# Split operands for one more expert, the first gated experts by halves, and the block quantised weights' column work moved

## The chip, the cores and the metric

The kernel runs on one core of one Trainium2 chip. The metric is the device time of one execution in microseconds. The kernel before took 137.42 us (median of 3 runs, 137.28 to 137.87).

## The reference, cut to what matters

Two layers over `x` (4 x 256 tokens of 128 values). Each layer is a gated attention step and a gated feed forward step. The change lies in the first layer's feed forward step, a mixture of 8 experts with the two best chosen per token, and in when a part of the second layer's weights is prepared:

```python
logits = tokens @ router_w.T
topv, topi = jax.lax.top_k(logits, K)              # K = 2 of E = 8
w = jax.nn.softmax(topv, axis=-1)
gate = jnp.zeros((T, n_experts)).at[jnp.arange(T)[:, None], topi].add(w)
for e in range(n_experts):
    h = jax.nn.gelu(tokens @ w1[e].T, approximate=False)   # 128 -> 256
    y = h @ w2[e].T                                        # 256 -> 128
    out = out + gate[:, e:e + 1] * y
...
def lpbq_dequant(w):                  # second layer: gate, up and down weights
    wb = w.reshape(O, I // BLOCK, BLOCK)               # BLOCK = 32
    s = jnp.maximum(jnp.max(jnp.abs(wb), axis=-1, keepdims=True) / qmax, 1e-12)
    wq = jnp.clip(jnp.round(wb / s), -qmax - 1.0, qmax) * s
```

The inputs are float32, and the later quantisation of activations makes exactness matter, so every product is done in full float32.

## The kernel before, in words

Every engine has its program written out in order, with semaphores between them. The 1024 tokens are worked in two halves of 512 columns. All experts are computed for all tokens. The work of the experts is cut into 32 units: expert `e`, half `h` of the tokens, chunk `c` of the 256 hidden values. `UNIT[p]` says what unit `p` is, by the table `ORDER`.

For a unit, TensorE (PE) does `z_unit`: three float32r passes of 512 columns (high weights x high tokens L1421, low x high L1423, high x low L1426) into one of four banks. ScalarE (ACT) does the `gelu` (L573) out of the bank into `ge`. From unit 8 (`GATED`) on, VectorE (DVE) multiplies by the expert's gates (`gate_unit`, L1005) into `hm`. Then PE does the second product `y_unit`, which sums into bank 2 (half 0) or bank 3 (half 1). There are two ways for it:

- native: one float32 product (L1472), which the profile shows as two passes. This is for the experts in `NATIVE`.
- in split operands: ACT copies `hm` to a float32r high part (`high`, L579), DVE subtracts to get the low part (`low`, L1011), and PE does three float32r passes (L1323, L1324, and after a wait on the low part L1329). For this the second half of the expert's weights must be split as well: `high_weights` on ACT (L527) and `low_weights` on GpSimd (POOL, L433) take 512 columns for such an expert and 256 for a native one.

In the loop over `p` from 8 to 31, PE does `y_unit(p)` and then `z_unit(p + 4)`; DVE does `gate_unit(p + 1)`, then `low(p)` where unit `p` is split; ACT does `high(p)`, then `gelu(p + 2)`. Four buffers of each kind go round. The gates of a unit pair come as a broadcast row from memory (`rows_at`, four slots in `q_exp` and `q_soft`), which SyncE's queue (SP) requests.

Into the same loop other work is put at fixed `p`: the values of the quantised weights (`weight_values`, DVE L837), their nine transposes in three groups (`weight_columns`, PE L1483, each followed by two copies on ACT, L596 and L597, and a subtraction on POOL, `low_columns` L470), and the gates of experts 0 and 1 (L1018, L1021, L1026). Behind the unit 27, DVE adds the sum of half 0 (`experts_sum`, L1032). PE turns it to tokens (L1489), DVE takes its statistics (L1055, L767, L769), POOL raises the variance to -0.5 (L420, the fifth such instruction, behind the three `low_columns` in POOL's order), and DVE's `q_values` (L1068) waits for that and for PE's query products (L1554).

Of the kernel before, what the change touches and what calls it, by code (L numbers as in the profile page):

```python
# [7 lines left out]
TOKENS = BATCH * SEQ  # L8
HALVES = 2
HT = TOKENS // HALVES  # L10
# [3 lines left out]
EXPERTS = 8  # L14
FC = 2
# [24 lines left out]
def build(nc, x, packa, packb, rows, experts, lpbq, gates, out):  # L40
# [11 lines left out]
    with ctx:  # L52
# [3 lines left out]
        def sem(name):  # L56
            return ctx.enter_context(nc.semaphore(name))
# [126 lines left out]
        late_rows = [t[:, :, :].rearrange("p t d -> p (t d)") for t in (xn, x4)]  # L184
# [14 lines left out]
        def third(t, dt=None):  # L199
# [67 lines left out]
        late_in = [sem(f"late_in{e}") for e in range(2)]  # L267
# [5 lines left out]
        rows_in = [sem(f"rows_in{k}") for k in range(4)]  # L273
        we_high, we_split, z_ready = map(sem, ("we_high", "we_split", "z_ready"))
        gelu_done, gated, hi_done, lo_done, y_done = map(
            sem, ("gelu_done", "gated", "hi_done", "lo_done", "y_done"))
# [25 lines left out]
        FIRST = HALVES * FC  # L302
        LATE = 2
        GATED = LATE * FIRST
        NATIVE = (0, 1, 2, EXPERTS - 2, EXPERTS - 1)
        LAST = UNITS - 2 * FIRST
        ORDER = [0, 1, 4, 5, 2, 3] + list(range(6, LAST))
        ORDER += [LAST + e * FIRST + h * FC + c for h in range(HALVES) for e in range(2) for c in range(FC)]
        UNIT = [(u // FIRST, (u // FC) % HALVES, u % FC) for u in ORDER]
        RING = 4  # L310

# [3 lines left out]
        def split(e):  # L315
            return e not in NATIVE

# [9 lines left out]
        PAIRS = [UNIT[p][:2] for p in range(GATED, UNITS, FC)]  # L327

        def rows_at(k):

            return half(gate_rows[k % RING // HALVES], k % HALVES)
# [14 lines left out]
        def half(t, h):  # L346
            return t[:, h * HT:(h + 1) * HT]
# [22 lines left out]
        @block.sync  # L370
        def _(sp):
            xv = x.rearrange("b (t p) d -> p (b t) d", p=128)
            sp.dma_start(pa[:, :], packa).then_inc(pa_in, 16)
            sp.dma_start(xin[:, 0:TILES, :], xv[:, 0:TILES, :]).then_inc(x_in[0], 16)
            sp.dma_start(xin[:, TILES:, :], xv[:, TILES:, :]).then_inc(x_in[1], 16)
            sp.dma_start(pb[:, :], packb).then_inc(pb_in, 16)
            for k in range(2):
                part = slice(k * EXPERTS * 256, (k + 1) * EXPERTS * 256)
                sp.dma_start(wexp[:, part], experts[:, part]).then_inc(exp_in[k], 16)
            sp.dma_start(wq4[:, :, :], lpbq).then_inc(lpbq_in, 16)  # L380
            at = ROW["bq1"]
            sp.dma_start(bq_rows[:, :], rows[0:1, at:at + D].broadcast_to([128, D])).then_inc(bias_in, 16)
            for h in range(HALVES):
                sp.wait_ge(gateT_ready[h], 1)
                sp.dma_start(half(gates, h), half(gateT, h)).then_inc(gates_out[h], 16)
                sp.wait_ge(gates_out[h], 16)
                e = PAIRS[h][0]
                sp.dma_start(rows_at(h), half(gates, h)[e:e + 1, :].broadcast_to([128, HT])).then_inc(rows_in[h], 16)
            for k in range(HALVES, len(PAIRS)):
                e, h = PAIRS[k]  # L390
                if k >= RING:
                    sp.wait_ge(gated, (k - RING + 1) * FC)
                sp.dma_start(rows_at(k), half(gates, h)[e:e + 1, :].broadcast_to([128, HT]))\
                    .then_inc(rows_in[k % RING], 16)
                if k == RING - 1:
                    for late in range(LATE):
                        sp.dma_start(late_rows[late], gates[late:late + 1, :].broadcast_to([128, TOKENS]))\
                            .then_inc(late_in[late], 16)
            for n, k in enumerate(PARTS):
                sp.wait_ge(res_ready, n + 1)  # L400
                sp.dma_start(out[:, k], res[:, k]).then_inc(out_done, 16)
            sp.wait_ge(out_done, 16 * len(PARTS))
# [104 lines left out]
        def _(act):  # L507

            def evac(dst, src, ready, n, done):
                act.wait_ge(ready, n)  # L510
                act.activation(dst, src, ACT.Copy).then_inc(done, 1)  # L511
# [63 lines left out]
            def high(p):  # L575
                act.wait_ge(gated, p - GATED + 1)
                if slot_user(p) is not None:
                    act.wait_ge(y_done, slot_user(p) + 1)
                act.activation(h_hi[p % NB][:, :], hm[p % NB][:, :], ACT.Copy).then_inc(hi_done, 1)  # L579
# [9 lines left out]
            def first_expert(h):  # L589
                evac(half(y0, h), bank[h][:, :], y_done, ORDER.index(FC * h + FC - 1) + 1, y0_ready)  # L590

            def weight_columns(c):
                act.wait_ge(wT_mm, c + 1)
                src = bank[c % 2][:, 0:IC * D].rearrange("p (c d) -> p c d", d=D)
                k = slice(IC * c, IC * c + IC)
                act.activation(wT_hi[:, k, :], src, ACT.Copy)  # L596
                act.activation(wT[:, k, :], src, ACT.Copy).then_inc(wT_ready, 1)  # L597
# [26 lines left out]
            for p in range(GATED, UNITS):  # L624
                if split(UNIT[p][0]):
                    high(p)
                if GATED + NB <= p + 2 < UNITS:
                    gelu(p + 2)
                if p in (20, 22, 24):
                    weight_columns((p - 20) // 2)  # L630
                if p == 19:
                    evac(wqc[:, :], bank[1][:, 0:D], wqc_mm, 1, wqc_ready)
            act.wait_ge(pb_in, 16)
# [101 lines left out]
        def _(dve):  # L735
# [98 lines left out]
            def weight_values():  # L834

                dve.wait_ge(wb_scale, 1)
                dve.tensor_tensor(blocks(wb_i), wb_n[:, :, :], over_block(wb_s), ALU.mult).then_inc(wb_ready, 1)  # L837
# [157 lines left out]
            def gate_unit(p):  # L995
                k = pair_of(p)
                dve.wait_ge(gelu_done, p + 1)
                if UNIT[p][2] == 0:
                    dve.wait_ge(rows_in[k % RING], 16 * (k // RING + 1))
                if p >= GATED + NB:  # L1000
                    if split(UNIT[p - NB][0]):
                        dve.wait_ge(hi_done, split_count(p - NB))
                    else:
                        dve.wait_ge(y_done, p - NB + 1)
                dve.tensor_tensor(hm[p % NB][:, :], ge[p % NB][:, :], rows_at(k), ALU.mult).then_inc(gated, 1)  # L1005
# [22 lines left out]
            def experts_sum(h):  # L1028
# [2 lines left out]
                dve.wait_ge(late_gated, LATE * HALVES + h + 1)  # L1031
                dve.tensor_tensor(half(yT, h), bank[2 + h][:, :], half(y0, h), ALU.add).then_inc(yT_ready, 1)  # L1032

            gate_unit(GATED)
            for p in range(GATED, UNITS):
                if p + 1 < UNITS:
                    gate_unit(p + 1)
                if split(UNIT[p][0]):
                    low(p)
                if p == 11:  # L1040
                    weight_values()
                elif p in (13, 14):
                    late_gate(1, p - 13)
                elif p in (16, 17):
                    late_gate(0, p - 16)
                elif p in (19, 20):
                    late_sum(p - 19)
                elif p == UNITS - 4:
                    experts_sum(0)
# [233 lines left out]
            for n in range(WHOLE, IC * HALVES):  # L1283
                c, h = n // HALVES, n % HALVES
# [11 lines left out]
        def _(pe):  # L1296
# [178 lines left out]
            def weight_columns(c):  # L1475
                pe.wait_ge(wb_ready, 1)
                pe.wait_ge(late_gated, HALVES)
                if c >= 2:
                    pe.wait_ge(wT_ready, c - 1)
                if c == 1:  # L1480
                    pe.wait_ge(wqc_ready, 1)
                for k in range(IC):
                    last = pe.transpose(bank[c % 2][:, k * D:(k + 1) * D], wb_i[:, IC * c + k, :], ident[:, :])  # L1483
                last.then_inc(wT_mm, 1)
# [41 lines left out]
            for p in range(GATED, UNITS):  # L1526
                if p == UNITS - 3:
                    experts_to_tokens(0)
                y_unit(p)
                if p + NB < UNITS:  # L1530
                    z_unit(p + NB)
                if p == 16:
                    pe.wait_ge(centre_ready, 1)
                    pe.wait_ge(late_gated, HALVES)
                    mm(bank[1][:, 0:D], centre[:, :], B("wqT"), start=True, stop=True).then_inc(wqc_mm, 1)
                if p in (17, 19, 21):
                    weight_columns((p - 17) // 2)

            def key_products(k):

# [109 lines left out]
            for n in range(IC * HALVES):  # L1650
                c, h = n // HALVES, n % HALVES
                w = 2 * IC + c
                pe.wait_ge((ohi_dve, ohi_ready)[h], c + 1)
                for m in (range(1), range(1, len(PARTS)))[h]:
                    dst, k = part_bank(m), PARTS[m]
# [41 lines left out]
```

## Time and profile before

| what | value |
|---|---|
| median of 3 runs | 137.42 us |
| the profiled execution | 137.44 us |
| its span, first to last instruction | 135.6 us |
| PE busy | 112.7 us (83%) |
| DVE busy | 112.6 us (83%) |
| ACT busy | 82.5 us (61%) |
| POOL busy | 38.1 us (28%) |
| mean granted TensorE clock | 0.947 |

The span leaves 1.8 us of the execution outside it. A PE instruction's duration in the timeline overlaps the next one's, since matmuls are pipelined; what a pass costs is the distance from its start to the next start, which is what the chain of waits shows. The expert units take the stretch from 19.85 to 75.46 us of the span.

### The profile page before, as it was taken

How to read it: one execution, taken by the hardware profiler on the slowest of the kernel's cores; microseconds unless marked ns; L12 is line 12 of the kernel's file. 1: busy time of each engine (PE TensorE's matmuls, PEld its weight loads, DVE VectorE, ACT ScalarE, POOL GpSimd, SP SyncE). 2: the span in 40 equal slices, each digit the busy share in tenths (PEclk: the TensorE clock that was granted, in tenths of full speed). 3: DMA queues.
4: the chain of work that ended last, by engine and by line, in shares of the span. 5: the costliest groups of instructions: out<-in, count | busy, mean ns of one | idle time of the engine just before them, and what ended most of it. 6: DMA issues, size and time to landing. Idle time of an engine off the chain costs nothing.

```text
span 135.6 us, 1958 instructions
## 1 busy us (share of the span) xinstructions
PE 112.7 (83%) x590; PEld 81.7 (60%) x590; DVE 112.6 (83%) x329; ACT 82.5 (61%) x159; POOL 38.1 (28%) x59
## 2 busy tenths in 40 slices
PE   6999989999999999999999999785999400059990
PEld 4587767466565788877665768664778200036670
DVE  5798988799419999999949698879788998799872
ACT  3344294917755658787636124249888999970730
POOL 1017402230359920059400292633011030100000
PEclk9999999999999999999999999999999985556998
DMA  4998000000248722333000000000000000000004
GB/s 117 301 408 321 3 0 0 0 0 5 82 166 320 274 73 94 64 99 80 0 5 0 0 0 2 0 0 7 0 0 0 0 2 0 0 0 0 5 0 155
DMA packets 4413, 8.76 MB, mean 65 GB/s; under 512 B 417, under 2 KB 1825, under 8 KB 4146
## 3 DMA queue, kind: packets, MB, share of 16 engines
q1 hardware_dynamic: 4400, 8.62, 18.8%
q8 instruction: 5, 0.08, 0.2%
q14 instruction: 6, 0.05, 0.1%
q10 hardware_dynamic: 2, 0.00, 0.0%
HBM read 8.07 MB, written 0.56 MB: 64 GB/s over the span
## 4 chain that ended last, share of the span: by engine, by line
PE 55%; DVE 23%; issue 9%; ACT 6%; POOL 4%; DVEq 0%; POOLq 0%
PE bank L1472 8%; PE bank L1421 6%; PE bank L1423 5%; PE bank L1426 5%; PE bank L1452 4%; PE bank L1303 3%; DVE amax_u L1167 3%; DVE amax_g L1167 3%; PE bank L1329 3%; PE bank L1324 2%; PE bank L1323 2%; POOL q_soft L493 2%; PE bank L1657 2%; DVE hidden L1212 2%; DVE nx L1217 2%
## 5 line engine op out<-in xcount | busy, mean ns | idle before, releaser
L1303 PE MATMUL bank<-zero 128*128 128x256 f16 x112 | 18.3, 316 | 14.9 <-ACT ng L717 13.6
L573 ACT ACTIVATE hidden<-bank 128x512 f32<-128x512 f32 x32 | 18.4, 592 | 12.3 <-PE bank L1426 11.1
L1303 PEld LDWEIGHTS bank<-zero 128*128 128x128 f16 x112 | 12.3, 113 | 18.5 <-ACT ng L717 14.0
L1421 PE MATMUL bank<-xhi,we_hi 128*128 128x512 f32 x32 | 17.1, 533 | 0.0
L1005 DVE TENSOR_TENSOR hidden<-hidden,q_exp 128x512 f32<-128x512 f32 x12 | 10.1, 868 | 4.8 <-DMA q_exp<-gates 2.9
L420 POOL TENSOR_TENSOR rstd<-var,neg_half 128x4 f32<-128x4 f32 x7 | 7.1, 1015 | 20.5 <-DVE var L769 20.5
L1423 PE MATMUL bank<-xhi,we_lo 128*128 128x512 f32 x32 | 12.6, 394 | 0.0
L1426 PE MATMUL bank<-xlo,we_hi 128*128 128x512 f32 x32 | 12.0, 395 | 0.0
L1472 PE MATMUL bank<-hidden,wexp 128*128 128x512 f32 x24 | 11.9, 592 | 0.0
L433 POOL TENSOR_TENSOR we_lo<-wexp,we_hi 128x256 fp32r<-128x256 f32 (+1 forms) x8 | 8.0, 1007 | 11.8 <-DVE gate L940 8.6
L579 ACT ACTIVATE high_parts<-hidden 128x512 fp32r<-128x512 f32 x12 | 7.6, 634 | 4.4 <-DVE hidden L1005 4.3
L470 POOL TENSOR_TENSOR wT_lo<-wT,wT_hi 128x384 fp32r<-128x384 f32 x3 | 7.0, 2351 | 11.1 <-ACT wT L597 11.1
L1005 DVE TENSOR_TENSOR hidden<-hidden,q_soft 128x512 f32<-128x512 f32 x12 | 8.6, 718 | 0.9 <-ACT hidden L573 0.9
L1011 DVE TENSOR_TENSOR low_parts<-hidden,high_parts 128x512 fp32r<-128x512 f32 x12 | 9.0, 753 | 0.1
L1423 PEld LDWEIGHTS bank<-xhi,we_lo 128*128 128x128 f32 x32 | 6.1, 189 | 3.1 <-issue 2.4
L1421 PEld LDWEIGHTS bank<-xhi,we_hi 128*128 128x128 f32 x32 | 6.1, 189 | 3.0 <-issue 2.4
L1452 PE MATMUL bank<-hidden,wexp 128*128 128x512 f32 x16 | 7.6, 597 | 0.3 <-ACT y L511 0.3
L1426 PEld LDWEIGHTS bank<-xlo,we_hi 128*128 128x128 f32 x32 | 6.0, 188 | 1.4
L511 ACT ACTIVATE hidden<-bank 128x512 f32<-128x512 f32 x4 | 2.4, 597 | 5.9 <-PE bank L1593 4.4
L1472 PEld LDWEIGHTS bank<-hidden,wexp 128*128 128x128 f32 x24 | 4.4, 189 | 1.8 <-issue 0.7
L1329 PE MATMUL bank<-low_parts,we_hi 128*128 128x512 f32 x12 | 5.2, 435 | 0.0
L728 ACT ACTIVATE wexp<-stream,mul_o 128x512 int16<-128x512 f32 x3 | 2.1, 712 | 4.8 <-DVE mul_o L1155 4.8
(277 smaller groups left out, 293.8 us busy)
## 6 DMA issues: line engine op xcount, KB each, us to landing
wexp<-in_experts SPq DMA_DIRECT2D x2, 1024.0 KB, 8.2
q_exp<-gates SPq DMA_DIRECT2D x6, 256.0 KB, 3.2
q_soft<-gates SPq DMA_DIRECT2D x6, 256.0 KB, 3.3
wq<-in_lpbq SPq DMA_DIRECT2D x1, 576.0 KB, 10.2
stream<-in_x SPq DMA_DIRECT2D x2, 256.0 KB, 3.9
xn<-gates SPq DMA_DIRECT2D x1, 512.0 KB, 6.6
x<-gates SPq DMA_DIRECT2D x1, 512.0 KB, 7.3
pa<-in_packa SPq DMA_DIRECT2D x1, 325.0 KB, 3.1
```

Source lines behind the costliest of these rows:

```text
L433: pool.tensor_tensor(w_lo[e][:, cols], raw(e)[:, cols], w_hi[e][:, cols].bitcast(f32), ALU.subtract)\
L573: act.activation(ge[p % NB][:, :], bank[4 + p % NB][:, :], ACT.Gelu).then_inc(gelu_done, 1)
L1005: dve.tensor_tensor(hm[p % NB][:, :], ge[p % NB][:, :], rows_at(k), ALU.mult).then_inc(gated, 1)
L1011: dve.tensor_tensor(h_lo[p % NB][:, :], hm[p % NB][:, :], h_hi[p % NB][:, :].bitcast(f32), ALU.subtract).then_inc(lo_done, 1)
L1167: largest = dve.tensor_reduce(amax[k][:, n:n + 1], bank[n][:, :], X, ALU.max, apply_absolute_value=True)
L1303: mm(bank[b][:, 0:256], zero16[:, 0:128], zero16[:, 0:256], start=True, stop=True)
L1329: return mm(dst, whi, xl, start=False, stop=stop)
L1421: mm(out_, w_hi[e][:, k], half(xhi, h), start=True, stop=False)
L1423: mm(out_, w_lo[e][:, k], half(xhi, h), start=False, stop=False)
L1426: mm(out_, w_hi[e][:, k], half(xlo, h), start=False, stop=True).then_inc(z_ready, 1)
L1452: mm(bank[h][:, :], raw(e)[:, k], ge[p % NB][:, :], start=c == 0, stop=c == FC - 1).then_inc(y_done, 1)
L1472: last = mm(bank[2 + h][:, :], raw(e)[:, k], hm[p % NB][:, :], start=start, stop=stop)
```

## The change

It has four parts. Expert 6 leaves `NATIVE`: its four units (24, 25, 28, 29) are in split operands. Experts 2 and 3 are ordered by halves: units 8 to 15 were expert 2 half 0, expert 2 half 1, expert 3 half 0, expert 3 half 1, and now are expert 2 half 0, expert 3 half 0, expert 2 half 1, expert 3 half 1; the gate rows are requested to match. `weight_values` stands ahead of the first `gate_unit` instead of in iteration 11. And `weight_columns` stands three units further on, on PE at 20, 22, 24 (was 17, 19, 21) and on ACT at 23, 25, 27 (was 20, 22, 24).

```diff
-        NATIVE = (0, 1, 2, EXPERTS - 2, EXPERTS - 1)
+        NATIVE = (0, 1, LATE, EXPERTS - 1)
         LAST = UNITS - 2 * FIRST
-        ORDER = [0, 1, 4, 5, 2, 3] + list(range(6, LAST))
-        ORDER += [LAST + e * FIRST + h * FC + c for h in range(HALVES) for e in range(2) for c in range(FC)]
+
+        def by_halves(first):
+            return [first + e * FIRST + h * FC + c for h in range(HALVES) for e in range(2) for c in range(FC)]
+
+        ORDER = by_halves(0) + by_halves(GATED) + list(range(2 * GATED, LAST)) + by_halves(LAST)
...
-                e = PAIRS[h][0]
-                sp.dma_start(rows_at(h), half(gates, h)[e:e + 1, :].broadcast_to([128, HT])).then_inc(rows_in[h], 16)
+                for k in range(LATE * h, LATE * h + LATE):
+                    e = PAIRS[k][0]
+                    sp.dma_start(rows_at(k), half(gates, h)[e:e + 1, :].broadcast_to([128, HT]))\
+                        .then_inc(rows_in[k], 16)
+            for late in range(LATE):
+                sp.dma_start(late_rows[late], gates[late:late + 1, :].broadcast_to([128, TOKENS]))\
+                    .then_inc(late_in[late], 16)
...
-                if p in (20, 22, 24):
-                    weight_columns((p - 20) // 2)
+                if p in (23, 25, 27):
+                    weight_columns((p - 23) // 2)
...
+            weight_values()
             gate_unit(GATED)
             for p in range(GATED, UNITS):
+                if p == GATED + FIRST - 1:
+                    low(p)
                 if p + 1 < UNITS:
                     gate_unit(p + 1)
-                if split(UNIT[p][0]):
+                if split(UNIT[p][0]) and p != GATED + FIRST - 1:
                     low(p)
-                if p == 11:
-                    weight_values()
-                elif p in (13, 14):
+                if p in (13, 14):
                     late_gate(1, p - 13)
...
-                if p in (17, 19, 21):
-                    weight_columns((p - 17) // 2)
+                if p in (20, 22, 24):
+                    weight_columns((p - 20) // 2)
```

The line numbers of the changed kernel are 3 or 4 higher: its L1008 is L1005 of before, L1014 is L1011, L1327, L1328 and L1333 are L1323, L1324 and L1329, L1476 is L1472, L1487 is L1483.

On DVE, from the last instruction of the gates of half 1 on, before:

```order
L940 TENSOR_TENSOR gate<-top1,top2 128x32
L1005 TENSOR_TENSOR hidden<-hidden,q_exp 128x512 x4
L1005 TENSOR_TENSOR hidden<-hidden,q_soft 128x512
L837 TENSOR_TENSOR wb_i<-ng,wb_s 128x1152
L1005 TENSOR_TENSOR hidden<-hidden,q_soft 128x512
L1011 TENSOR_TENSOR low_parts<-hidden,high_parts 128x512
L1005 TENSOR_TENSOR hidden<-hidden,q_soft 128x512
L1011 TENSOR_TENSOR low_parts<-hidden,high_parts 128x512
L1021 TENSOR_TENSOR x4T<-bank0,x4 128x512
```

The same place now, where `wb_i` is the weights' values and the four `q_exp` rows are units 8 to 11:

```order
L943 TENSOR_TENSOR gate<-top1,top2 128x32
L840 TENSOR_TENSOR wb_i<-ng,wb_s 128x1152
L1008 TENSOR_TENSOR hidden<-hidden,q_exp 128x512 x4
L1014 TENSOR_TENSOR low_parts<-hidden,high_parts 128x512 x2
L1008 TENSOR_TENSOR hidden<-hidden,q_soft 128x512 x3
L1024 TENSOR_TENSOR x4T<-bank0,x4 128x512
```

The weights' values moved ahead of unit 8, and the first two low parts (units 10 and 11) stand ahead of the gate of unit 12.

On PE, from the last `z_unit` but two (unit 29, bank 5) to the end of the units, before:

```order
L1426 MATMUL bank5<-xlo,we_hi 128x512
L1472 MATMUL bank2<-hidden,wexp 128x512
L1421 MATMUL bank6<-xhi,we_hi 128x512
L1423 MATMUL bank6<-xhi,we_lo 128x512
L1426 MATMUL bank6<-xlo,we_hi 128x512
L1472 MATMUL bank2<-hidden,wexp 128x512
L1421 MATMUL bank7<-xhi,we_hi 128x512
L1423 MATMUL bank7<-xhi,we_lo 128x512
L1426 MATMUL bank7<-xlo,we_hi 128x512
L1472 MATMUL bank3<-hidden,wexp 128x512
L1489 MATMUL bank4<-ident,xT 128x128 x4
L1472 MATMUL bank3<-hidden,wexp 128x512 x3
```

The same place now, from unit 31's first products (bank 7) on:

```order
L1425 MATMUL bank7<-xhi,we_hi 128x512
L1427 MATMUL bank7<-xhi,we_lo 128x512
L1430 MATMUL bank7<-xlo,we_hi 128x512
L1327 MATMUL bank3<-high_parts,we_hi 128x512
L1328 MATMUL bank3<-high_parts,we_lo 128x512
L1333 MATMUL bank3<-low_parts,we_hi 128x512
L1493 MATMUL bank4<-ident,xT 128x128 x4
L1327 MATMUL bank3<-high_parts,we_hi 128x512
L1328 MATMUL bank3<-high_parts,we_lo 128x512
L1333 MATMUL bank3<-low_parts,we_hi 128x512
L1476 MATMUL bank3<-hidden,wexp 128x512 x2
```

Units 28 and 29, on either side of the four transposes, are three passes each in place of one native product.

On DVE, from the gates of units 27 to 29 to the statistics of half 0, before:

```order
L1005 TENSOR_TENSOR hidden<-hidden,q_exp 128x512 x3
L1005 TENSOR_TENSOR hidden<-hidden,q_soft 128x512 x2
L1032 TENSOR_TENSOR xT<-bank2,y0 128x512
L1005 TENSOR_TENSOR hidden<-hidden,q_soft 128x512 x2
L1055 BN_STATS stats<-bank4 128x6 x4
```

The same place now, from the gate of unit 27 on:

```order
L1008 TENSOR_TENSOR hidden<-hidden,q_exp 128x512
L1008 TENSOR_TENSOR hidden<-hidden,q_soft 128x512 x2
L1014 TENSOR_TENSOR low_parts<-hidden,high_parts 128x512
L1035 TENSOR_TENSOR xT<-bank2,y0 128x512
L1008 TENSOR_TENSOR hidden<-hidden,q_soft 128x512
L1014 TENSOR_TENSOR low_parts<-hidden,high_parts 128x512
L1008 TENSOR_TENSOR hidden<-hidden,q_soft 128x512
L1059 BN_STATS stats<-bank4 128x6 x4
```

One low part (unit 28) now stands ahead of the sum of half 0, and one (unit 29) between it and the statistics.

## Rows read from the trace of the kernel before

**Rows 1.** The page: the granted clock in 40 slices.

```profile
PEclk9999999999999999999999999999999985556998
```

**Rows 2.** Chain that ended last: start, us, what.

```profile
39.24 0.86 PE bank L1472 x2
...
61.15 0.30 PE bank L1329
...
62.15 0.33 PE bank L1483 x3
...
64.34 0.33 PE bank L1329
...
65.37 0.86 PE bank L1472 x2
66.23 0.23 PE bank L1421
...
70.89 0.23 PE bank L1421
...
72.45 0.44 PE bank L1489 x4
...
75.46 0.91 PE bank L1554 x8
...
76.49 1.13 DVE q_exp L1068 x4
```

**Rows 3.** Timeline of DVE: start, us, instruction, and idle time before with its releaser.

```profile
36.55 1.29 DVE L1005 TENSOR_TENSOR hidden<-hidden,q_exp 128x512 f32<-128x512 f32 x2 [1.88 <-ACT hidden L573]
40.76 1.93 DVE L1005 TENSOR_TENSOR hidden<-hidden,q_exp 128x512 f32<-128x512 f32 x2 [2.92 <-DMA q_exp<-gates]
...
43.23 1.37 DVE L837 TENSOR_TENSOR wb_i<-ng,wb_s 128x1152 f32<-128x1152 int16 x1
...
61.41 0.68 DVE L1011 TENSOR_TENSOR low_parts<-hidden,high_parts 128x512 fp32r<-128x512 f32 x1
62.02 0.68 DVE L1005 TENSOR_TENSOR hidden<-hidden,q_exp 128x512 f32<-128x512 f32 x1
62.75 1.37 DVE L1011 TENSOR_TENSOR low_parts<-hidden,high_parts 128x512 fp32r<-128x512 f32 x1
64.04 3.51 DVE L1005 TENSOR_TENSOR hidden<-hidden,q_exp 128x512 f32<-128x512 f32 x3
...
69.15 0.69 DVE L1005 TENSOR_TENSOR hidden<-hidden,q_soft 128x512 f32<-128x512 f32 x1 [0.86 <-ACT hidden L573]
...
72.92 0.89 DVE L1055 BATCH_NORM_STATS2 stats<-bank 128x6 f32<-128x128 f32 x4
```

**Rows 4.** Timeline of POOL, the same columns.

```profile
59.04 4.54 POOL L470 TENSOR_TENSOR wT_lo<-wT,wT_hi 128x384 fp32r<-128x384 f32 x1 [10.74 <-ACT wT L597]
...
65.35 1.05 POOL L470 TENSOR_TENSOR wT_lo<-wT,wT_hi 128x384 fp32r<-128x384 f32 x1 [0.35 <-ACT wT L597]
74.51 1.01 POOL L420 TENSOR_TENSOR rstd<-var,neg_half 128x4 f32<-128x4 f32 x1 [8.10 <-DVE var L769]
```

**Rows 5.** Timeline of ACT, the same columns.

```profile
36.90 0.61 ACT L527 ACTIVATE we_hi<-wexp 128x512 fp32r<-128x512 f32 x1
38.58 1.29 ACT L573 ACTIVATE hidden<-bank 128x512 f32<-128x512 f32 x2 [1.06 <-PE bank L1426]
39.77 0.71 ACT L527 ACTIVATE we_hi<-wexp 128x256 fp32r<-128x256 f32 x2
...
58.09 0.49 ACT L596 ACTIVATE wT_hi<-bank 128x384 fp32r<-128x384 f32 x1
...
62.08 0.64 ACT L579 ACTIVATE high_parts<-hidden 128x512 fp32r<-128x512 f32 x1
...
68.52 0.60 ACT L573 ACTIVATE hidden<-bank 128x512 f32<-128x512 f32 x1 [0.95 <-PE bank L1426]
```

**Rows 6.** The tile low_parts, its DVE instructions: ns min/median/max, first and last start.

```profile
L1011 DVE TENSOR_TENSOR low_parts<-hidden,high_parts x12: 674/676/1371, 45.1 to 62.7; 128x512 fp32r<-128x512 f32 x12
```

More of the change, by code:

```diff
@@ L386, in _ @@
                 sp.wait_ge(gates_out[h], 16)
-                e = PAIRS[h][0]
-                sp.dma_start(rows_at(h), half(gates, h)[e:e + 1, :].broadcast_to([128, HT])).then_inc(rows_in[h], 16)
-            for k in range(HALVES, len(PAIRS)):
+                for k in range(LATE * h, LATE * h + LATE):
[5 more added lines that the diff above has]
+                    .then_inc(late_in[late], 16)
+            for k in range(RING, len(PAIRS)):
                 e, h = PAIRS[k]
-                if k >= RING:
-                    sp.wait_ge(gated, (k - RING + 1) * FC)
+                sp.wait_ge(gated, (k - RING + 1) * FC)
                 sp.dma_start(rows_at(k), half(gates, h)[e:e + 1, :].broadcast_to([128, HT]))\
                     .then_inc(rows_in[k % RING], 16)
[L395 to L398, printed above, removed]
             for n, k in enumerate(PARTS):
```

## The prediction

> **What bounds the kernel now.** I read the chain of waits over the expert units first. From 61 to 76 us every step of it is PE, one pass behind the other: a pass of 512 columns costs 0.23 us, a native second product 0.86, three transposes of the weights 0.33 [rows 2]. The clock is at full speed there [rows 1], the higher of its two levels, 2.4 GHz. From unit 24 to unit 27 one unit costs (70.89 - 66.23) / 3 = 1.55 us, so three passes cost 1.55 - 0.86 = 0.70 (0.69 to 0.70, by the rounding). PE is the bound of the whole stretch, and only work taken off it, or a wait of it, changes its length.
>
> Then the DVE timeline, because DVE feeds PE the low parts. From 43.2 to 69 us it is without a pause worth naming, and has lost 1.88 us on ACT and 2.92 us on the gates' transfer before that [rows 3]. It is as full as PE is, but not in front of it: two L1329 passes, the ones that wait for DVE's low part, cost 0.30 and 0.33 us in place of 0.23 [rows 2]. Those 0.17 us are all that PE waits for it.
>
> Behind the units the chain goes from PE's last product (ends 75.46) through the query products (0.91) to DVE's L1068 at 76.49 [rows 2]. Beside it a second path ends only slightly earlier: the statistics of half 0 start at 72.92 [rows 3], POOL's power starts at 74.51 and takes 1.01 [rows 4], so it is done at 75.52. L1068 needs both. The second path has 76.49 - 75.52 = 0.97 us of room. What comes after L1068 is a serial chain that the change doesn't touch; it moves with it.
>
> **The change part by part.**
>
> Expert 6 in split operands, on PE: 4 units, each 0.86 - 0.70 = 0.16 less. 4 x 0.16 = 0.64 us off the bound. All four lie on the path, two before the unit 27 and two behind it.
>
> The same on ACT and POOL, in preparation: `high_weights(6)` takes 512 columns in place of 256. On ACT that is 0.61 against 0.71 / 2 = 0.36, so 0.25 more; behind it ACT was idle until the next bank was done, and a pair of gelus before it starts at 38.58 [rows 5], so it costs nothing, and 0.25 us of one gelu if that idle time were gone. PE would still not feel it, since it comes back to that buffer four units later. On POOL it is 256 more columns, less than the 1.05 us that 384 columns take alone [rows 4], and what is queued behind it (small preparations) is needed from 75 us on.
>
> The same on DVE and ACT, in the units: 4 more `high` (0.64 each [rows 5]) and 4 more `low` (0.68 each, 0.61 from start to start, 61.41 to 62.02 [rows 3]). DVE gets 4 x 0.6 = 2.4 us more work in the last eight units. There it idled for 0.86 us before one gate [rows 3] and for as much about each of the others; 8 units of 1.55 = 12.4 us held 8 gates and one sum = 5.4 us. It has the room; the question is the order of the last few (below).
>
> Experts 2 and 3 by halves: no PE instruction is added or taken. Unit 10 is now of half 0, whose gates are requested directly behind the first row, so DVE can do gates 10 and 11 in the 2.92 us in which it waited for the transfer. That and `weight_values` ahead of unit 8 put DVE ahead by 1.2 + 1.37 = 2.6 us, less what it must wait for ACT. The price of the moved values: 1.37 us [rows 3] into an idle stretch of 1.88 us that ends at 36.55. Bound below 0; bound above, if POOL's weight splitting takes part of it, one such instruction of about 1.05: then gate 8 starts 0.5 late. PE takes unit 8 at 39.24 [rows 2], 2 us after gate 8's old end (36.55 + 0.68), so still nothing. Low part 11 stands ahead of gate 12 now, and waits for ACT: gelu pair from 38.58, then 0.61 + 0.36 of weights from 39.77, then high(10), gelu 12, high(11): 40.74 + 0.55 + 0.5 + 0.6 = 42.4. Gate 12 follows at 43.0. PE takes unit 10 at 39.24 + 2 x 1.55 = 42.35, unit 11 after 0.70 + 0.44 (four transposes of the residual) + 0.70 at 44.2, unit 12 as much later at 46.0. Nothing. What this part gives is the 0.17 us of PE waits, since DVE is now ahead where they were. 0 to 0.17; I take 0.17.
>
> The weight columns three units further on: PE has the same nine transposes, one group now behind unit 28's first product. No sum changes. But each group has a POOL instruction behind it (L470), and behind the third one POOL's power of the statistics.
>
> Walk through the end. PE before started unit 24 at 65.37. Now it is 65.37 - 0.33 (third group of transposes not yet done) - 0.17 = 64.87. Then 0.70 (y24), 0.70 (z28), 0.33, 0.70 (y25), 0.70 (z29): 68.0; 0.86 + 0.70 + 0.86: unit 27 ends at 70.42, against 70.89. Then z31 0.70, y28 0.70, transposes 0.44, y29 0.70, two native 1.72: 74.68, against 75.46. That is the whole gain, 0.78 to 0.81.
>
> ACT: gelu 29 from 68.04; the copies of the columns follow 0.50 later and take 0.74 to the next instruction, so high(28) starts at 69.3 and low(28) 0.67 later (62.08 to 62.75 [rows 3, 5]) at 69.96. POOL's third L470 starts at 69.5 (59.04 - 58.09 = 0.95 after the first copy starts [rows 4, 5]). Here lies the collision. In the trace DVE ran the one from 62.75 in 1.37 us and the next three in 3.51, while POOL did its three L470, the last until 66.4 [rows 3, 4]; the third of those three began after that and had the median's 0.68 [rows 6], so the two before it took (3.51 - 0.68) / 2 = 1.4 each. POOL's instruction alone took 1.05. A DVE instruction that starts while POOL has begun waits for the rest of it: 70.55 - 69.96 = 0.6. So low(28) ends at 71.2, the sum of half 0 at 71.8, just as PE wants it (71.82 + 0.1), gate 30 at 72.35, low(29) at 72.95 plus 0.1, where PE wants it at 72.7 (PE loses 0.3: 74.95), gate 31 at 73.6. The statistics start at 73.6 instead of 72.92. POOL's power then starts 74.51 - 72.92 = 1.59 later at 75.2 and is done at 76.2, and L1068 starts at 76.25 against 76.49: gain 0.24. Without the collision the statistics start at 73.0, the power is done at 75.6, PE's query products at 74.68 + 0.91 = 75.6, and L1068 starts at 75.7: gain 0.8.
>
> So the bounds of the gain are 0.24 and 0.81. The nearest rows (three of three DVE instructions stretched) speak for the collision; how much of POOL's 1.05 us overlaps hangs on tenths of a microsecond, so I take 0.35. The profiled execution took 137.44 and the median is 137.42, so the sum can be made on either: 137.42 - 0.35 = 137.07, rounded 137.1.
>
> The Trainium skill, page "SBUF — State Buffer", section "Who interferes with whom", says that a VectorE instruction with two SBUF inputs and a GpSimd one that reads SBUF exclude each other for a whole instruction, and that who issues first decides. The three long rows agree with that. The first L470 doesn't: it took 4.54 us from 59.04 on, although DVE instructions ended every 0.6 us [rows 4]; it got through only where DVE paused, at 62.7. By this rule of the Trainium skill it would have had its turn after at most 0.68 us. By the rule the third L470 costs DVE 0.6 once (gain 0.24); by the row it may instead never get in.
>
> **The rivals.**
>
> A: no collision, or one that hits an instruction with room. DVE is then late nowhere and PE gives the whole sum. For it: POOL may start some tenths earlier, and gate 31 has 1 us of room. Against it: DVE's order has six instructions in a row behind low(28). Gain 0.8, 136.6.
>
> B, slower: POOL is shut out. Its third L470 starts after low(28) has the port and stays out while DVE runs on without a pause, as the first did for 4.54 us; the power, which stands behind it on POOL, starts late. Place: POOL's L470 at 69.5 and its L420 behind it. DVE runs from 69.96 to the variance at 74.5; then 0.9 for the rest of L470, with a pause to wait for (the sum of half 1 from 74.7 to 75.3), then the power 1.0: done at about 77.2, L1068 at 77.3, 0.8 late, 138.2. If the statistics, which read banks, let POOL in, it is nothing. It decides from the point where the statistics or POOL's start are 0.9 us later than in the trace. Against it: DVE pauses between gate 29 (starts 0.63 behind gelu 29, as 69.15 does behind 68.52 [rows 3, 5], so it ends at 69.35) and low(28) at 69.96, and POOL's start falls into that pause.
>
> C: no gain to speak of: the second path is the bound with gate 31, low(29) and the statistics each a little later than walked (0.25 in all), 137.4. For it: the path has only 0.97 us of room and takes two low parts (1.2) into it. Against it: DVE had idle time before its gates there (0.86 before one [rows 3]), and the low part of unit 28 fills a part of it.
>
> **How the numbers follow.** Forecast (0.1 to 0.6 gained, 136.8 to 137.3): 0.50. A: 0.27. C: 0.14. B: 0.09. A measurement of this kernel tells 0.5% from no change, 0.69 us: faster is below 136.73, slower above 138.1. A falls below that in most of its cases and the forecast in none: faster 0.26. B reaches above in most: slower 0.07. Same 0.67. The range takes A's 136.5 in and goes to 137.6 for C and the nearest part of B; it leaves out B and the edges.
>
> **What would show it.** PE's second products of units 24, 25, 28 and 29 as three passes of 0.23 (L1327, L1328, L1333), and no L1333 longer than 0.24 from 45 to 65 us. DVE's gates 10 and 11 before 40.8 us, with the wait for the gates' transfer gone. The last native product ending 0.5 to 0.8 earlier than 75.46. The DVE instruction behind 69.5 us at 1.2 us or more, L1059 starting between 73.0 and 73.7, and L1072 at 75.7 (A), 76.2 (forecast) or 77.3 (B), with POOL as its releaser in the last two. It is wrong if PE waits for a low part of units 10 to 23, if the products' gain is not 0.16 each, or if something behind L1072 moves by more than 0.1 against it.

## The result and the profile after

The changed kernel takes 136.91 us (median of 20 runs), the kernel before beside it 137.46. The ratio is 0.9963, with a 95% interval of 0.9947 to 0.9979: 0.51 us faster (0.29 to 0.73). Forecast was 0.35, by the collision case. Every comparison here is of fast runs; of the twelve executions of "low part 29 first" below, one took 196.08 us at a granted clock of 0.565 and is left out.

The spans of the two profiles say 0.8 (135.6 to 134.8), and that is misleading. The chain of waits of the changed kernel (start, us, what):

```profile
38.83 0.86 PE bank L1476 x2
...
64.45 0.24 PE bank L1327
...
65.84 0.33 PE bank L1487 x3
66.17 0.23 PE bank L1327
...
69.12 0.87 PE bank L1476 x2
70.19 0.33 issue
70.56 0.56 issue
71.12 0.68 DVE hidden L1008
71.80 0.61 DVE low_parts L1014
72.45 0.50 PE bank L1333
72.95 1.72 PE bank L1476 x4
74.67 0.91 PE bank L1558 x8
75.69 1.13 DVE q_exp L1072 x4
```

Unit 8's product, where the changed part begins on PE, starts at 38.83 against 39.24 [rows 2]: 0.41 us are won before any changed instruction of PE. A second profile of the changed kernel (below) has unit 8 where the kernel before has it, at 39.14 against 39.08 in PE's timeline. So these 0.4 us are a difference between executions. What makes it isn't shown; it isn't the input's arrival, since DVE's first statistics of it start at 4.71 here, at 4.67 in the second profile and at 4.98 before. I therefore compare by one stretch, from the start of unit 8's product in PE's timeline to the start of DVE's L1068 (L1072 after). It is 76.49 - 39.08 = 37.41 us before and 75.69 - 38.67 = 37.02 after: 0.39 won, in keeping with the ratio. Behind it both profiles have 59.1 us. Without this correction the profile would have spoken for rival A (L1072 at 75.7).

Where it came from, by the same chain. Unit 8 to unit 24 takes 64.45 - 38.83 = 25.62 us against 65.37 - 39.24 = 26.13 [rows 2]; 0.33 of the 0.51 is the third group of transposes, which now comes later, and 0.18 the two waits. From unit 24 to the end of unit 27 everything is as walked: (69.12 + 0.87) - 64.45 = 5.54 against 5.55. Then, in place of 4.26 to the end of the units, 4.68: the low part of unit 29 came late. DVE and POOL there (start, us, instruction, idle time before):

```profile
68.24 0.69 DVE L1008 TENSOR_TENSOR hidden<-hidden,q_soft 128x512 f32<-128x512 f32 x1 [0.64 <-ACT hidden L576]
69.52 1.08 DVE L1014 TENSOR_TENSOR low_parts<-hidden,high_parts 128x512 fp32r<-128x512 f32 x1 [0.59 <-ACT high_parts L582]
70.52 0.68 DVE L1035 TENSOR_TENSOR xT<-bank,y 128x512 f32<-128x512 f32 x1
71.12 0.68 DVE L1008 TENSOR_TENSOR hidden<-hidden,q_soft 128x512 f32<-128x512 f32 x1
71.72 0.68 DVE L1014 TENSOR_TENSOR low_parts<-hidden,high_parts 128x512 fp32r<-128x512 f32 x1
...
72.92 0.88 DVE L1059 BATCH_NORM_STATS2 stats<-bank 128x6 f32<-128x128 f32 x4
```

```profile
69.05 1.00 POOL L473 TENSOR_TENSOR wT_lo<-wT,wT_hi 128x384 fp32r<-128x384 f32 x1 [1.99 <-ACT wT L600]
74.50 1.01 POOL L423 TENSOR_TENSOR rstd<-var,neg_half 128x4 f32<-128x4 f32 x1 [4.45 <-DVE var L772]
```

POOL's third subtraction starts at 69.05 in DVE's pause, DVE's low part of unit 28 starts at 69.52 and takes 1.08 in place of 0.68, everything behind it is 0.4 late, and PE gets the low part of unit 29 at 72.45, 0.47 behind the pass before it instead of 0.23, and loses another 0.1 on that pass: 0.34 of the 0.42. The rest lies before it: the four transposes wait for the sum of half 0. The collision of the forecast is there, at its place.

DVE at the beginning of the gated units, where it idled for 1.88 and 2.92 us [rows 3]:

```profile
34.19 1.35 DVE L840 TENSOR_TENSOR wb_i<-ng,wb_s 128x1152 f32<-128x1152 int16 x1
36.15 1.69 DVE L1008 TENSOR_TENSOR hidden<-hidden,q_exp 128x512 f32<-128x512 f32 x2 [0.61 <-ACT hidden L576]
38.80 1.38 DVE L1008 TENSOR_TENSOR hidden<-hidden,q_exp 128x512 f32<-128x512 f32 x2 [0.97 <-ACT hidden L576]
40.84 2.19 DVE L1014 TENSOR_TENSOR low_parts<-hidden,high_parts 128x512 fp32r<-128x512 f32 x2 [0.65 <-ACT high_parts L582]
...
46.89 0.95 DVE L1014 TENSOR_TENSOR low_parts<-hidden,high_parts 128x512 fp32r<-128x512 f32 x1
```

The wait for the transfer is gone, and gates 10 and 11 run at 38.80. What then stands beside POOL's longer splitting (40.06 to 42.48) are the low parts of units 10 and 11: they take 2.19 us for two, where one alone takes 0.68. No pass of PE waits for them.

### The profile page after: what moved, and what is told of

The parts are those of the page before. It is cut to its first block, busy times and chain, and to the rows that moved or that the text cites. A ratio compares the mean times of both kernels' runs of the same rounds, so it can differ in the third digit from the quotient of the medians.

```text
span 134.8 us, 1982 instructions
## 1 busy us (share of the span) xinstructions
PE 111.8 (83%) x594; PEld 82.4 (61%) x594; DVE 114.7 (85%) x333; ACT 84.5 (63%) x163; POOL 34.9 (26%) x59
## 4 chain that ended last, share of the span: by engine, by line
PE 44%; DVE 29%; issue 10%; ACT 6%; POOL 4%; DMA 3%; DVEq 0%; POOLq 0%; SPq 0%
PE bank L1425 6%; PE bank L1427 5%; PE bank L1430 5%; PE bank L1476 5%; PE bank L1456 4%; PE bank L1333 3%; PE bank L1328 3%; PE bank L1327 3%; DVE amax_u L1171 3%; DVE amax_g L1171 3%; DMA stream<-in_x 3%; POOL q_soft L496 2%; PE bank L1661 2%; DVE stats L777 2%; DVE hidden L1216 2%
## 5 line engine op out<-in xcount | busy, mean ns | idle before, releaser
L1425 PE MATMUL bank<-xhi,we_hi 128*128 128x512 f32 x32 | 16.3, 508 | 0.0
L1014 DVE TENSOR_TENSOR low_parts<-hidden,high_parts 128x512 fp32r<-128x512 f32 x16 | 12.8, 804 | 1.8 <-ACT high_parts L582 1.8
L436 POOL TENSOR_TENSOR we_lo<-wexp,we_hi 128x256 fp32r<-128x256 f32 (+1 forms) x8 | 10.0, 1254 | 10.6 <-DVE gate L943 8.6
L582 ACT ACTIVATE high_parts<-hidden 128x512 fp32r<-128x512 f32 x16 | 10.1, 631 | 0.0
L1008 DVE TENSOR_TENSOR hidden<-hidden,q_exp 128x512 f32<-128x512 f32 x12 | 8.5, 720 | 1.8 <-ACT hidden L576 1.8
L1008 DVE TENSOR_TENSOR hidden<-hidden,q_soft 128x512 f32<-128x512 f32 x12 | 8.6, 724 | 1.7 <-ACT hidden L576 1.7
L473 POOL TENSOR_TENSOR wT_lo<-wT,wT_hi 128x384 fp32r<-128x384 f32 x3 | 3.1, 1045 | 19.6 <-ACT wT L600 19.6
L1476 PE MATMUL bank<-hidden,wexp 128*128 128x512 f32 x16 | 8.0, 592 | 0.0
L1456 PE MATMUL bank<-hidden,wexp 128*128 128x512 f32 x16 | 7.6, 597 | 0.3 <-ACT y L514 0.3
L1333 PE MATMUL bank<-low_parts,we_hi 128*128 128x512 f32 x16 | 6.7, 421 | 0.1
L1327 PE MATMUL bank<-high_parts,we_hi 128*128 128x512 f32 x16 | 6.7, 419 | 0.0
L1328 PE MATMUL bank<-high_parts,we_lo 128*128 128x512 f32 x16 | 6.3, 396 | 0.0
```

Of the source, the lines that this page charges most:

```text
L1014: dve.tensor_tensor(h_lo[p % NB][:, :], hm[p % NB][:, :], h_hi[p % NB][:, :].bitcast(f32), ALU.subtract).then_inc(lo_done, 1)
L1327: mm(dst, whi, xh, start=start, stop=False)
L1328: mm(dst, wlo, xh, start=False, stop=False)
L1333: return mm(dst, whi, xl, start=False, stop=stop)
L1425: mm(out_, w_hi[e][:, k], half(xhi, h), start=True, stop=False)
L1456: mm(bank[h][:, :], raw(e)[:, k], ge[p % NB][:, :], start=c == 0, stop=c == FC - 1).then_inc(y_done, 1)
```

## Experiments

Each kernel below was timed in five rounds beside the kernel before (the first row of the changed kernel has 20 runs). An edit is made to the changed kernel where nothing else is said. The last column is the stretch of its profile named above.

| kernel | ratio to before, 95% interval | stretch, us |
|---|---|---|
| before | 1 | 37.41 |
| changed | 0.9963 (0.9947 to 0.9979) | 37.02 |
| changed, again | 0.9961 (0.9936 to 0.9986) | 37.03 |
| expert 6 alone | 1.0111 (1.0087 to 1.0135) | 38.96 |
| all but expert 6 | 0.9977 (0.9951 to 1.0003) | 37.26 |
| values back | 0.9969 (0.9952 to 0.9987) | 37.04 |
| columns back | 0.9949 (0.9935 to 0.9963) | 36.94 |
| old order of experts 2 and 3 | 0.9994 (0.9974 to 1.0014) | 37.41 |
| the same, POOL's splitting late | 0.9964 (0.9940 to 0.9988) | 37.01 |
| POOL's third subtraction late | 0.9946 (0.9923 to 0.9969) | 36.66 |
| the same again | 0.9937 (0.9915 to 0.9960) | 36.64 |
| low part 29 first | 0.9943 (0.9922 to 0.9963) | 36.95 |
| expert 2 split too | 1.0065 (1.0039 to 1.0090) | 37.89 |

**Expert 6 alone**, on the kernel before.

```diff
-        NATIVE = (0, 1, 2, EXPERTS - 2, EXPERTS - 1)
+        NATIVE = (0, 1, 2, EXPERTS - 1)
```

> The kernel before with expert 6 in split operands and nothing else changed. Theory (the parts need each other): PE is given 0.64 us less work, but DVE's low part of unit 24 stands in the stretch from 62.7 to 66.4 us in which POOL's three subtractions of the weight columns stretch DVE's instructions to 1.4 us; the low part of unit 24 ends near 66.8 and PE, which wants it at 65.8, waits 1 us. Time 0.2 to 0.5 us longer than before, ratio 1.002 to 1.004, and one L1329 pass behind 65 us that waits for DVE by 0.5 us or more. Rival (the parts add up): the whole 0.64 us less the collision at the end, ratio 0.996 to 0.997.

It is 1.5 us slower, three times what the theory allowed, and the rival, that the parts add up, is refuted. Its DVE and PE timelines around unit 24:

```profile
63.64 1.38 DVE L1011 TENSOR_TENSOR low_parts<-hidden,high_parts 128x512 fp32r<-128x512 f32 x1
64.94 1.50 DVE L1005 TENSOR_TENSOR hidden<-hidden,q_exp 128x512 f32<-128x512 f32 x1
66.36 1.49 DVE L1011 TENSOR_TENSOR low_parts<-hidden,high_parts 128x512 fp32r<-128x512 f32 x1
67.77 0.68 DVE L1005 TENSOR_TENSOR hidden<-hidden,q_exp 128x512 f32<-128x512 f32 x1
```

```profile
66.35 0.40 PE L1324 MATMUL bank<-high_parts,we_lo 128*128 128x512 f32 x1
67.90 0.49 PE L1329 MATMUL bank<-low_parts,we_hi 128*128 128x512 f32 x1 [1.16 <-DVE low_parts L1011]
```

The mechanism expected is there: the low part of unit 24 is the third of three stretched DVE instructions. PE waits 67.90 - 66.58 = 1.3 us for it. The rest is in the main a second cost that I had set to nothing. POOL's splitting of expert 6's weights is 256 columns longer, and it runs against the gates of units 10 and 11, which have just waited for their transfer. Its DVE and POOL:

```profile
41.14 2.43 DVE L1005 TENSOR_TENSOR hidden<-hidden,q_exp 128x512 f32<-128x512 f32 x2 [3.15 <-DMA q_exp<-gates]
```

```profile
40.61 2.41 POOL L433 TENSOR_TENSOR we_lo<-wexp,we_hi 128x512 fp32r<-128x512 f32 x2 [1.47 <-ACT we_hi L527]
```

The two gates take 2.43 us where they took 1.93 [rows 3]. They also start 0.24 us later against unit 8 (41.14 - 39.22 = 1.92, before 40.76 - 39.08 = 1.68), because the transfer landed later in this execution; the edit doesn't explain that part. DVE has no lead in this kernel, so PE pays for both in waits from there on. In its timeline it loses 0.57 us at units 10 to 12, 0.36 at units 21 and 23 and 1.43 at unit 24, against 0.17 in the kernel before: 2.19 more, less the 0.64 it is spared, is the 1.55 of the stretch.

**All but expert 6**: the changed kernel with `NATIVE = (0, 1, LATE, EXPERTS - 2, EXPERTS - 1)`.

> The changed kernel with expert 6 native again: order by halves, weights' values ahead and columns three units on are kept. Theory: only the 0.17 us of PE waits are gained, ratio 0.9988 (0.998 to 1.000), the units from 8 to 31 take 36.05 us from the start of unit 8's product to the end of unit 31's against 36.22 before. Rival (the order is what helps, expert 6 gives nothing): ratio 0.996, as the whole change.

The stretch of the units from unit 8's product to the end of unit 31 is 75.16 - 39.11 = 36.05 by its chain, the expected number, and no PE instruction waits for a low part. The ratio, 0.9977, has an interval that holds the expected 0.9988 and the rival's 0.996 too, so the profile decides: 0.15 us are won in the stretch, not 0.39.

**POOL's third subtraction late**: the collision taken away.

```diff
-            for c in range(IC):
+            for c in range(IC - 1):
                 low_columns(c)
...
             rstd_of(5)
+            low_columns(IC - 1)
```

> The changed kernel with POOL's third subtraction of the weight columns behind its power of the statistics of half 0 (the fifth), where DVE has finished with the units. Theory: DVE's low part of unit 28 takes 0.6 from start to start in place of 1.0, the low part of unit 29 is there when PE wants it, PE's wait of 0.34 us on it is gone and the statistics start 0.4 us earlier. 0.3 us less than the changed kernel, ratio to before 0.9938 to 0.9945. Rival (the wait comes from ACT's high part or the order on DVE): no difference to the changed kernel, 0.996.

> The changed kernel with POOL's third subtraction behind its fifth power, once more, to tell it from the changed kernel. Theory: 0.36 us less than the changed kernel beside it, ratio to before 0.9935 to 0.9945, 36.7 us on the same stretch. Rival (the first measurement was chance, the profile's 0.36 us is given back behind L1072): the two are within 0.1 us.

DVE's low part of unit 28 is short again and PE takes unit 29's without the gap:

```profile
69.85 0.69 DVE L1015 TENSOR_TENSOR low_parts<-hidden,high_parts 128x512 fp32r<-128x512 f32 x1 [0.59 <-ACT high_parts L583]
70.46 0.69 DVE L1036 TENSOR_TENSOR xT<-bank,y 128x512 f32<-128x512 f32 x1
```

```profile
72.21 0.40 PE L1329 MATMUL bank<-high_parts,we_lo 128*128 128x512 f32 x1
72.44 0.46 PE L1334 MATMUL bank<-low_parts,we_hi 128*128 128x512 f32 x1
```

The stretch is 0.36 and 0.39 us shorter than the changed kernel's, both times as expected. This is the fastest kernel of the study, 136.62 and 136.64 us, 0.75 us and more under the kernel before. Against the changed kernel beside it (136.85) it is 0.23 us by the medians, between the expected 0.36 and the rival's 0.1, and the intervals overlap, so what it adds to the changed kernel is shown by the profiles and not by the times.

The rival was right in a part that the stretch can't show. From unit 8's product to the start of the last instruction the changed kernel again takes 132.47 - 39.14 = 93.33 us, and these two take 132.06 - 39.00 = 93.06 and 132.25 - 39.13 = 93.12: 0.27 and 0.21 less, in keeping with the 0.23 of the medians. The rest is given back at 40 float16 products with a tile of zeros behind 119 us, which stand in the chain that ended last. The granted clock is at its lower level there (0.50, 1.2 GHz) and comes back within the microsecond from 125 to 126 in all three profiles. They take 7.24 us in the changed kernel again and 7.34 and 7.40 here, where they start earlier and more of them falls under the lower level:

```profile
119.48 7.34 PE bank L1308 x40
```

**The changed kernel again.**

> The changed kernel itself, beside the next two on the same chip. Expected ratio to before 0.9963, as its first measurement, and 37.0 us from the start of unit 8's product on PE to the start of L1072 on DVE.

Both numbers came as expected (0.9961 and 37.03), with unit 8 at 39.14 and L1072 at 76.17.

**Low part 29 first**: on DVE, `low(29)` ahead of `gate_unit(30)`, with the collision left in.

```diff
-                if p == GATED + FIRST - 1:
+                if p in (GATED + FIRST - 1, UNITS - 3):
                     low(p)
```

> The changed kernel with DVE's low part of unit 29 ahead of the gate of unit 30. Theory: PE's wait of 0.34 us for the low part of unit 29 is gone, since it is done 0.6 us earlier, but DVE's statistics start no earlier, so POOL's power (done at 75.5 us of the changed kernel's profile) now sets L1072 and only 0.1 us is gained: ratio 0.995 to 0.996. Rival (PE's end alone decides): 0.3 us gained, as with the other edit, ratio 0.994.

PE no longer waits for a low part, and the new wait is the expected one, POOL's power, 0.07 us below the changed kernel:

```profile
76.14 1.13 DVE L1072 SCALAR_TENSOR_TENSOR q_exp<-bank,rstd,bq_rows 128x128 f32<-128x128 f32 x4 [0.45 <-POOL rstd L423]
```

The ratio (0.9943) is lower than the theory's and would fit the rival; its interval holds both. The stretch (36.95) and the releaser speak for the theory.

**Values back**: `weight_values()` in iteration 11 again.

> The changed kernel with the weights' values back in iteration 11 of DVE's loop. In the changed kernel the low part of unit 14 starts at 46.9 us and PE reads it at about 49.6, so DVE is some 1.9 us ahead. Theory (the lead is larger than needed): 1.37 us less what DVE idles there (0.7) is taken from it, DVE stays 1.2 us ahead, PE waits nowhere new, ratio to before 0.996 as the changed kernel (0.9945 to 0.9975). Rival (the moved values pay for expert 6): PE waits for low parts of units 20 to 25 and the ratio is 1.000 or more.

**Columns back**: PE's groups at 17, 19, 21 and ACT's at 20, 22, 24.

> The changed kernel with the weight columns at their old units on PE and ACT. Theory (DVE's lead carries the collision): POOL's three subtractions are stretched or shut out from 59 us on and then stretch three DVE instructions by 0.8 us each around 62 to 66 us, 2.4 us against a lead of 1.9; PE waits 0 to 0.6 us for the low parts of units 24 and 25, and the collision at unit 28 is gone (0.34 less). Ratio 0.9935 to 0.998. Rival (the columns' move is what makes expert 6 pay): a wait of 1 us or more for the low part of unit 24 as in the kernel with expert 6 alone, ratio 1.003 or more.

Neither part is needed by itself once the order by halves is there; both taken back together was not run. With the values back the stretch is 37.04, and the only pass that waits for a low part is that of unit 29, as in the changed kernel. With the columns back it is 36.94, if anything shorter: three DVE instructions are stretched to 1.10, 1.22 and 1.32 us at 59.5, 62.6 and 65.8, the last of them costs PE 0.33 us, and the wait at unit 29 is gone.

**Old order of experts 2 and 3**: the kernel before with expert 6, the values and the columns as in the changed one.

> The kernel before with expert 6 split, the values ahead and the columns three units on, but experts 2 and 3 in the old order. Theory: against the kernel before DVE loses 0.5 us to POOL's longer weight splitting at 41 to 43 us and wins 1.3 by the moved values, so it is about 1.2 us ahead of PE, enough: ratio 0.996 (0.9945 to 0.9985), and the 2.9 us wait of DVE for the gates' transfer is there again. Rival (the order by halves gives DVE the lead that expert 6 needs): PE waits for low parts by 0.5 us or more in all, ratio 1.000 or more.

The theory was wrong and the rival's time is nearer: 0.9994, the stretch exactly as before. But the rival's mechanism is not there. The only pass that waits for a low part is again that of unit 29; what PE waits for are the gates of units 10 and 11. PE takes units 9, 10 and 11 at 40.28, 42.09 and 43.72, so 0.26 and 0.08 us more than 1.55 lie before 10 and 11, and DVE needs 2.69 us for their gates:

```profile
40.38 2.69 DVE L1005 TENSOR_TENSOR hidden<-hidden,q_exp 128x512 f32<-128x512 f32 x2 [2.50 <-DMA q_exp<-gates]
```

**The same, POOL's splitting late**: the weights of experts 6 and 7 split behind POOL's small preparations.

```diff
-            for e in range(4, EXPERTS):
+            for e in range(4, EXPERTS - 2):
                 low_weights(e)
...
             pool.drain().then_inc(const_late, 1)
+            for e in range(EXPERTS - 2, EXPERTS):
+                low_weights(e)
```

> The kernel with the old order of experts 2 and 3 (ratio 0.9994), and POOL's splitting of the weights of experts 6 and 7 behind its small preparations (after 45 us). Theory (what the old order loses is the gates of units 10 and 11, which wait for the transfer until 40.4 us and then run against POOL's splitting of 512 columns): the two gates take 1.9 us or less in place of 2.7, PE's waits of 0.35 us for them are gone, ratio 0.9965 to 0.9975 and a stretch of 37.05 us. Rival (DVE's lead as a whole is too small in the old order): the same 0.35 us are lost later, ratio 0.999 to 1.000.

```profile
40.48 1.55 DVE L1007 TENSOR_TENSOR hidden<-hidden,q_exp 128x512 f32<-128x512 f32 x2 [2.48 <-DMA q_exp<-gates]
```

The two gates take 1.55 us, PE takes units 10 and 11 at 41.95 and 43.50, 1.55 apart, and the whole 0.4 us is back (37.01), with the old order. DVE still pays: the next two gates, beside the splitting that now starts at 42.52, take 2.64 us, but there PE waits for nothing. So the order by halves is worth nothing in itself here: it takes gates 10 and 11 out of the way of POOL's longer splitting.

**Expert 2 split too**, on the kernel with POOL's third subtraction late, with the high parts of units 8 and 9 ahead of gelu 10 and low part 9 ahead of gate 10.

> The changed kernel with POOL's third subtraction behind its fifth power, and expert 2 in split operands as well; ACT's high parts of units 8 and 9 stand ahead of gelu 10, DVE's low parts of 8 and 9 each ahead of gate 10. PE is given another 4 x 0.16 = 0.64 us less. Theory (DVE and ACT idle enough between 36 and 47 us, 2.9 us on DVE in the changed kernel): ratio 0.990 (0.989 to 0.9925). Rival (256 more columns on ACT and POOL and four low parts arrive too late or eat DVE's lead): PE waits 0.6 us or more for them, ratio 0.9945 or more, slower than the kernel with POOL's subtraction moved alone.

The rival won by more than it asked for: 1.2 us slower than without it by the stretch, and 1.6 to 1.8 by the ratios. The profile is of one of the two shortest of its six executions (137.58, median 138.31) and doesn't show the rest. The passes that wait for a low part lost (who waited, for whom, us in total, times, longest):

```profile
PEld bank L1336 <- DVE low_parts L1017: 2.7, 6, 0.7
```

DVE's two low parts of units 8 and 9 took 2.21 us and gates 10 and 11 took 2.39, against POOL's splitting of weights again. Idle time counted over DVE's timeline was not time at which DVE could have worked at 0.68 us an instruction.

## Why the prediction was right, and where its terms were off

Faster, by less than 0.5%, with the sum of 0.81 cut short by one collision: this held. The sum and the place of the collision held by their own steps; what the collision costs did not, and that the 0.35 fits so well is in part luck.

- Expert 6 on PE, 0.64: between the kernels with and without it, free of PE's wait at unit 29, the stretch is 37.26 and 36.66, a difference of 0.60. Right.
- The two waits, 0.17: 0.18 in the chain, 0.15 in the kernel without expert 6. Right in size. I gave them to the order by halves and the moved values; in the old order with POOL's splitting late they are gone too, so the order is not needed for them.
- The collision at unit 28: right in place and cause, and POOL was not shut out (rival B): its third subtraction took 1.00. The size was off. I let DVE wait for the whole rest of POOL's instruction (0.6); it took 1.08 and the next began 1.00 behind it, 0.40 late. The walk had the statistics at 73.6, 0.7 behind the kernel before; the trace has them at 72.92, with the 0.41 of the earlier start added 73.33, 0.4 behind. PE lost 0.34 at unit 29 (walked: 0.3) and 0.08 more at the transposes ahead of it, which the walk had on time.
- Who sets L1072: wrong. The walk said POOL's power, done at 76.2, 0.3 behind the query products (74.95 + 0.91). In the trace it ends at 75.51 and PE's products release L1072 at 75.69. It was near: with PE's wait taken away alone, the power is the releaser. So the gain is PE's own, the sum of 0.81 less the 0.42 that PE lost, which is the 0.39 measured, and not the 0.24 of the walk; the 0.35 taken stood between the bounds and not on the walk.
- The signs I had named failed where these two terms stand: the DVE instruction behind 69.5 us took 1.08 and not 1.2 or more, POOL wasn't the releaser, and the last native product ended, with the 0.41 taken off, 0.38 earlier and not 0.5 to 0.8. The others came: no L1333 above 0.24 from 45 to 65 us, gates 10 and 11 before 40.8, nothing moved behind L1072.
- The 256 more columns on POOL, set to nothing because nobody waits for POOL's result: the step that was wrong in kind. POOL's cost falls on DVE, 0.5 us on two gates. It was hidden by the order by halves, which I had valued at the 0.17 us of waits alone: undoing it costs 0.39 (37.41 against 37.02), and nothing once POOL's work is moved (37.01).
- The moved values and columns, which I made part of DVE's lead: 0.02 and less than nothing, each taken back alone. The lead was larger than needed.
- "What comes after L1068 ... moves with it": so it did in the two profiles (59.1 us), but not when another 0.36 us were won: 0.1 to 0.2 us of those were given back at the lower clock level behind 119 us.

## What to carry to other kernels

Price an instruction on GpSimd by what it does to the VectorE instructions beside it, not by who waits for its result: here two pieces of it, each with microseconds to spare, cost 0.36 and 0.40 us of the stretch by where they stood. When a saving needs several edits, take each back alone: two of the four were idle so, and moving one loop on POOL did as much as the reordering. And compare two profiles over a stretch that begins at the change, since 0.4 us of the 0.8 between these two spans were there before it; then look at the end as well, where a part of what the stretch wins may be lost.

## What the runs showed of the hardware

The Trainium skill, page "SBUF — State Buffer", section "Who interferes with whom", lets the one who issues first hold the shared ports for the whole instruction. The traces agree where the two start close together: the moved values start on DVE at 34.19 and take 1.35, and POOL's splitting, which starts behind them, takes 2.33 where it took 1.28. POOL before, and after:

```profile
34.75 1.28 POOL L433 TENSOR_TENSOR we_lo<-wexp,we_hi 128x512 fp32r<-128x512 f32 x1 [6.12 <-DVE gate L940]
```

```profile
34.35 2.33 POOL L436 TENSOR_TENSOR we_lo<-wexp,we_hi 128x512 fp32r<-128x512 f32 x1 [6.12 <-DVE gate L943]
```

They agree in sign and not in size at unit 28, where a DVE instruction that starts 0.53 us before POOL's ends loses 0.40. And one row has no place in the rule: the first of POOL's subtractions before the change took 4.54 us [rows 4], beside a row of DVE instructions without a pause, while all three take 1.00 to 1.12 after it. The first and the third start in a pause of DVE, and the second 0.24 us before the instruction that runs ends and a pause begins:

```profile
62.81 1.01 POOL L473 TENSOR_TENSOR wT_lo<-wT,wT_hi 128x384 fp32r<-128x384 f32 x1 [15.52 <-ACT wT L600]
65.93 1.12 POOL L473 TENSOR_TENSOR wT_lo<-wT,wT_hi 128x384 fp32r<-128x384 f32 x1 [2.12 <-ACT wT L600]
```

With the columns back the third starts in a row of DVE instructions whose next break, from 65.66 to 65.77, is 0.11 us long, and takes 1.25 us. So if it is a pause that lets POOL in, a tenth of a microsecond was enough there; it was not tried by itself.
